# Stacked queries built by masked copies on three engines instead of a trip through HBM, and four relative terms moved ahead in TensorE's order

## The chip, the cores and the metric

The kernel is written directly in instructions for one Trainium2 chip and runs on its 8 cores, one program with other data on each. The metric is device time in microseconds of the slowest core, over one execution. The engines of a core are TensorE (PE, with PEld for its weight loads), VectorE (DVE), ScalarE (ACT), GpSimd (POOL) and SyncE (SP). Each runs its own list of instructions in order and waits on semaphores. SP, ACT and POOL can issue DMAs.

## The reference, cut to what matters

One decoder layer: self-attention with relative positions, cross-attention over a context of 1024 tokens, and a mixture of experts, each with a residual and a layer norm. The part that the change touches is the start of self-attention:

```python
Q = (q @ Wq + bq).reshape(b, s, h, d).transpose(0, 2, 1, 3)      # b 4, s 512, h 16, d 16
K = (q @ Wk + bk).reshape(b, s, h, d).transpose(0, 2, 1, 3)
scores = jnp.einsum('bhid,bhjd->bhij', Q, K) / jnp.sqrt(jnp.asarray(d, q.dtype))
rel_idx = jnp.clip(pos[None, :] - pos[:, None] + MAX_REL, 0, 2 * MAX_REL)
rel_emb = rel_table[rel_idx]
scores = scores + jnp.einsum('bhid,ijd->bhij', Q, rel_emb)
attn = jax.nn.softmax(scores, axis=-1)
```

Beside it, in the same stretch of time, the kernel normalises the context of the cross-attention and begins on its keys and values: `ctx = layer_norm(context)`, `kv = ctx @ Wkv`, keys rotated by cos and sin.

## The kernel before

**Tiling.** Each core has 256 query tokens (two tiles of 128), 512 key tokens and the 1024 context tokens of its batch element. A unit n (0 to 31) is one head and one query tile of self-attention; a pair mm is two units.

**Stacks.** To keep fp32 accuracy, queries and keys are split into a high and a low part (`q_hl`, `k_hl`: 128 partitions, part, 2 chunks, tokens). `scores(n)` (line 728) multiplies 96 rows at once: three blocks of 32 rows, (high key, high query), (low key, high query), (high key, low query). `kst` and `qst` hold these blocks (`PARTS_K`, `PARTS_Q`). A head has 16 of the 32 rows, and the other 16 are zero in `qst`. The stacked queries are made so: POOL clears `qst` (line 504), SP writes `q_hl` to a scratch tensor in HBM (line 416, two DMAs) and reads it back into `qst` in six DMAs (line 426), and PE waits for `q_in`. `kst` is filled by twelve DMAs from SBUF to SBUF (line 447, semaphore `k_in`).

**Relative terms.** `relative(n)` on PE (line 719) multiplies `qst` of the unit with the table `rel_x`, 256 or 384 columns, into the PSUM bank MISC. There is one such bank, so `relative(n)` waits until ACT has copied term n-1 to `r_sb` (line 1129, semaphore `r_done`). SP writes each pair to `scratch_r` (line 438, `relative_out`) and reads it back skewed into `bias` (line 460, `relative_in`). ACT's copies of pair mm from 2 on wait for the write of pair mm-2 (`r_out`). DVE adds the bias to the scores and takes the maximum (line 1364, `biased`), ACT takes the exponential (line 1135), PE turns it (740) and weighs the values (754).

**The table.** POOL makes `rel_x` from the table `rel` (lines 516 to 526), which SP loads as its eighth DMA (line 410). Then POOL splits the key weights (line 509).

**The context.** DVE takes the statistics of eight context tiles (line 1296) and the variance (lines 139 to 145); ACT takes log and exponential (lines 1067, 1069); DVE refines the root and makes `c_shift` (1308); ACT normalises two tiles (1077, `c_norm`), rounds weights (1073), and so on. PE turns two normalised tiles (`turn_context`, line 646), DVE applies the gain (1329), ACT rounds to `c_hi` (1081), `c_lo` follows (388), and PE computes pieces of cross keys and values (`keys(i)` line 682, `values(i)` line 705).

**PE's order.** Warm-up, Q, K, `values_self(0)`, then `keep_busy`: 6 and then 9 matmuls that only keep the engine busy (line 652), `turn_context(0)`, `values_self(1)`, `turn_context(1)`, `keys(0)`, and then (lines 782 to 802) the first seven relative terms between pieces of cross keys and values. Then `scores(0)` and a loop over units in which step n issues one or two relative terms ahead, `scores(n+1)`, pieces and turns. Each engine has its own list, written out by hand.

## Time and profile before

| | |
|---|---|
| median of 3 executions | 248.27 us (247.65, 248.27, 259.23) |
| profiled execution, its own time | 246.97 us |
| its span, slowest core (core 6) | 245.2 us |
| spans of the other cores | 238.0 to 244.9 us |
| PE / DVE / ACT / POOL busy, share of the span | 92% / 64% / 51% / 32% |

The profile is of one execution, read on its slowest core. Between the span and the time of that execution lie 1.8 us outside the first and the last instruction. A line of the timeline gives the start and the duration in us, the engine, the line of the kernel, the operation, what it writes and reads, and in brackets how long the engine sat idle before it and what released it.

### The profile page before, as it was taken

What the parts mean: (1) busy time and instruction counts of PE and PEld (TensorE: products, weight loads), DVE (VectorE), ACT (ScalarE), POOL (GpSimd) and SP (SyncE); (2) the same over time, 40 slices, a digit from 0 to 9 for tenths busy, and PEclk for the clock granted to TensorE, in tenths of its full rate; (3) what the DMA queues carried; (4) which work ended last, traced back from release to release, by engine and by line L of the source; (5) the groups of instructions that cost most, each with busy time, mean ns of one, the idle gap of its engine ahead of it and who ended that gap; (6) DMA issues with size and microseconds to landing.
All of it is one profiled execution on the core that took longest, in us unless ns stands there. A gap on an engine that the chain in (4) does not pass through costs nothing.

```text
span 245.2 us, 6283 instructions; the slowest of 8 cores (238.0 to 245.2 us)
## 1 busy us (share of the span) xinstructions
PE 224.5 (92%) x2506; PEld 172.1 (70%) x2506; DVE 158.1 (64%) x306; ACT 126.0 (51%) x248; POOL 77.7 (32%) x93
## 2 busy tenths in 40 slices
PE   6999975999998899999889999999999999989980
PEld 6678764978877578776776867776776657747760
DVE  3194842787769968415469597969785595563754
ACT  2126754998797974442447364357344540221871
POOL 6044451632275613160418523227940000000000
...
GB/s 132 232 351 171 229 149 288 209 232 206 284 210 319 204 185 0 174 0 0 3 3 3 0 3 3 24 152 128 92 147 186 59 0 3 0 57 50 3 0 43
DMA packets 17350, 27.78 MB, mean 113 GB/s; under 512 B 1733, under 2 KB 12746, under 8 KB 17066
## 3 DMA queue, kind: packets, MB, share of 16 engines
...
q14 instruction: 8, 0.07, 0.1%
...
## 4 chain that ended last, share of the span: by engine, by line
PE 71%; DMA 10%; DVE 9%; issue 5%; ACT 4%; DVEq 0%; ACTq 0%
PE ps L898 11%; PE ps L879 11%; PE ps L682 6%; PE ps L705 5%; PE ps L740 4%; DMA scratch_r<-r_sb 4%; DMA bias<-scratch_r 4%; PE ps L927 3%; PE ps L843 3%; PE ps L981 3%; PE ps L911 3%; PE ps L652 3%; PE ps L754 2%; DMA w_self<-in_Wq 2%; PE ps L997 2%
## 5 line engine op out<-in xcount | busy, mean ns | idle before, releaser
L1230 ACT ACTIVATE probs<-ps 128x1024 f32<-128x1024 f32 x32 | 31.1, 1022 | 25.7 <-PE ps L879 25.7
L1477 DVE TENSOR_SCALAR probs<-probs 128x1024 f32<-128x1024 f32 x32 | 25.1, 796 | 16.7 <-ACT probs L1230 16.7
L537 POOL TENSOR_TENSOR key<-rot_a,rot_b 128x256 f32<-128x256 f32 x16 | 14.3, 891 | 55.1 <-DVE rot_b L1347 54.8
L898 PE MATMUL ps<-probs,val 128*32 128x256 f32 x512 | 30.9, 382 | 0.5 <-DVE probs L1477 0.5
L552 POOL TENSOR_TENSOR k_l<-key,k_h 128x512 fp32r<-128x512 f32 x16 | 21.9, 1367 | 20.4 <-ACT k_h L1112 20.4
L1364 DVE CUSTOM_DVE_ANT_0 sc<-ps,bias 128x512 f32<-128x512 f32 x32 | 21.5, 683 | 9.1 <-DMA bias<-scratch_r 5.7
L879 PE MATMUL ps<-q,k_h 32*128 32x256 f32 x512 | 25.2, 290 | 0.8 <-ACT q L1197 0.7
L1135 ACT ACTIVATE probs<-sc,neg_max 128x512 f32<-128x512 f32 x32 | 23.3, 728 | 3.4 <-PE ps L740 2.6
L879 PEld LDWEIGHTS ps<-q,k_h 32*128 32x128 f32 x512 | 19.0, 185 | 6.5 <-issue 5.3
L898 PEld LDWEIGHTS ps<-probs,val 128*32 128x32 f32 x512 | 15.0, 109 | 11.2 <-DVE probs L1477 1.0
L1483 DVE TENSOR_TENSOR pairs<-probs 128x1024 f32<-128x1024 f32 x16 | 21.8, 1364 | 0.6
L740 PE MATMUL ps<-ident,probs 128*128 128x128 f32 x128 | 19.6, 276 | 2.7 <-DVE probs_t L1372 2.2
L1372 DVE COPY probs_t<-ps 128x512 f32<-128x512 f32 x21 | 14.4, 687 | 10.1 <-PE ps L740 10.0
L682 PE MATMUL ps<-c_hi,w_hi 128*128 128x256 f32 x64 | 19.9, 311 | 0.7 <-DVE c_lo L388 0.4
L740 PEld LDWEIGHTS ps<-ident,probs 128*128 128x128 f32 x128 | 14.3, 140 | 7.7 <-issue 7.1
L1129 ACT COPY r_sb<-ps 128x256 f32<-128x256 f32 (+1 forms) x32 | 13.7, 429 | 9.3 <-DMA scratch_r<-r_sb 4.7
L682 PE MATMUL ps<-c_lo,w_hi 128*128 128x256 f32 x64 | 18.5, 289 | 0.0
L682 PE MATMUL ps<-c_hi,w_lo 128*128 128x256 f32 x64 | 18.4, 288 | 0.0
L719 PE MATMUL ps<-rel_x,qst 96*128 96x256 f32 (+1 forms) x32 | 12.4, 388 | 4.2 <-ACT r_sb L1129 4.2
L682 PEld LDWEIGHTS ps<-c_hi,w_hi 128*128 128x128 f32 x64 | 12.6, 197 | 3.8 <-issue 3.6
L705 PE MATMUL ps<-w_hi,c_hi 128*128 128x512 f32 x32 | 13.7, 428 | 0.6 <-ACT val L1100 0.4
L538 POOL TENSOR_TENSOR key<-rot_a,rot_b 128x256 f32<-128x256 f32 x16 | 13.9, 872 | 0.0
...
## 6 DMA issues: line engine op xcount, KB each, us to landing
...
bias<-scratch_r SPq DMA_DIRECT2D x8, 256.0 KB, 4.4
kst<-k_hl SPq DMA_DIRECT2D x12, 128.0 KB, 5.8
...
ctx_in<-in_ctx SPq DMA_DIRECT2D x4, 256.0 KB, 10.6
...
trig<-in_trig SPq DMA_DIRECT2D x4, 256.0 KB, 6.3
```

What stands on the lines that cost most here:

```text
L552: pool.tensor_tensor(k_lo, key[:, i % 2], k_hi.bitcast(F32), ALU.subtract).then_inc(klo_done, 1)
L682: mm = pe.matmul(ps[:, keys_bank(i), part * QUARTER:(part + 1) * QUARTER], w[:, 0, c, cols], a[:, tokens, c, :], start=(c == n == part == ...
L705: mm = pe.matmul(ps[:, values_bank(i), :], a[:, t, c, :], w[:, 1, c, :], start=(c == n == 0), stop=(c == KC - 1 and n == 2))
L740: mm = pe.transpose(ps[:, PT_BANK, s * P:(s + 1) * P], probs_1[:, u % P1_RING, s * P:(s + 1) * P], ident[:])
L879: mm = pe.matmul(ps[:, h, kk_ * NQ:(kk_ + 1) * NQ], k_part[mine, 2 * g + part, t * P:(t + 1) * P], q2[mine, p % 2, part_q, part, :], start ...
L898: mm = pe.matmul(ps[h * XR:(h + 1) * XR, XO_BANK, part * NQ:(part + 1) * NQ], val[:, 2 * j + kk_, o:o + XR], probs_2[:, (2 * d + h // 2) % ...
L1135: act.activation(probs_1[:, n % P1_RING, :], sc[:, n % SC_RING, :], ACT.Exp, scale=-1.0, bias=neg_max[:, n:n + 1], accum_out=den[:, n:n + ...
L1230: act.activation(probs_2[:, b % PROBS], ps[:, 2 * a:2 * a + 2, :], ACT.Exp, scale=XD ** -0.5).then_inc(exp2_done, 1)
L1364: dve.tensor_tensor_reduce(sc[:, n % SC_RING, :], ps[:, S_BANKS[n % 2], :], bias[:, mm % 3, n % 2, :], -DH ** -0.5, BIG, ALU.add, ALU.min, ...
L1372: dve.tensor_copy(probs_t[:, quad % 2, u % 4, :], ps[:, PT_BANK, :]).then_inc(pt_dve, 1)
L1477: dve.tensor_scalar(probs_2[:, b % PROBS], probs_2[:, b % PROBS], CLIP_HI, CLIP_LO, ALU.min, ALU.max).then_inc(clip_done, 1)
L1483: dve.tensor_tensor(pairs[:, d % 2], both[:, :, 0], both[:, :, 1], ALU.add).then_inc(add2_done, 1)
```

## The change

- `qst` is no longer cleared, and its trip through `scratch_q` is gone: two writes and six reads on SP, with the waits for them.
- POOL builds `head_mask`, [128, 2], whose column a is 1 in the rows of the heads of parity a and else 0, with ten small memsets, one after another.
- `query_stack(r, j, a)`: source block j (32 partitions) of `q_hl`, times the mask column a, into block r of `qst`: 32 partitions, 512 elements. 24 such copies: ACT has 10 (`activation` with the mask as scale; high part), DVE 10 (`tensor_scalar`; 8 of them of the low part, behind both `query_rest`), POOL 4, one after another, behind `rel_x`.
- The load of `rel` moves to ACT's DMA queue, ahead of `Wv`.
- On PE, `relative(0)` to `relative(3)` stand right behind `values_self(0)`, each followed by two fill matmuls in place of six together; the nine stay. PE waits for all 24 copies and `rel_x` before them.
- On ACT, the 10 copies stand ahead of `high_keys(0)`; the copies of the terms 0 and 1 stand ahead of the logarithm of the variance, those of 2 and 3 behind the exponential and ahead of `high_keys(1)` and the first `normalise_context`.
- On DVE, the 10 copies stand ahead of the context statistics.
- The second chunk of K goes to PSUM bank 6 instead of 2 (MISC), so `keys(0)` waits for `k_lo`.
- On SP, `relative_out(0)`, `relative_out(1)` come ahead of the stacking of the keys, and `relative_in(0)`, `relative_in(1)` stand between its three groups of four DMAs.

```diff
@@ -85,7 +85,7 @@
-FILL_VALUES, FILL_STATS = 6, 9
+FILL_VALUES, FILL_STATS = 2, 9
@@ -173,7 +172,7 @@
-    PREP_Q, PREP_K, PREP_V, C_BANKS = (0, 4), (1, 2), (3, 1), (7, 0, 3, 4)
+    PREP_Q, PREP_K, PREP_V, C_BANKS = (0, 4), (1, 6), (3, 1), (7, 0, 3, 4)
@@ -299,6 +299,10 @@
+    ACT_STACKS = tuple((0, j) for j in range(P // HP)) + tuple((1, j) for j in (2,))
+    DVE_STACKS = tuple((2, j) for j in range(P // HP)) + tuple((1, j) for j in (3,))
+    POOL_STACKS = tuple((1, j) for j in (0, 1))
@@ -327,6 +331,12 @@
+    def query_stack(r, j, a):
+        rows = slice(j * HP, (j + 1) * HP)
+        return (qst[r * HP:(r + 1) * HP, :, a, :].rearrange("x (c j) n -> x j c n", j=P // HP)[:, j],
+                q_hl[rows, PARTS_Q[r]].bitcast(F32), head_mask[rows, a:a + 1])
@@ -407,24 +417,12 @@
             sp.dma_start(c_in[:, 2 * i:2 * i + 2, :], src).then_inc(ctx_in[i], 16)
-        sp.dma_start(rel, io["rel8"]).then_inc(rel_in, 16)
         sp.dma_start(stage_0[:, 0], io["xWkv"][0, 0]).then_inc(w_in[0][0], 16)
-        for c in range(KC):
-            sp.wait_ge(q_lo, c + 1)
-            sp.dma_start(scr_q[:, c * P:(c + 1) * P, :].rearrange("t p n -> p t n"), q_hl[:, :, c, :].bitcast(F32)).then_inc(qscr_out, 16)
         sp.dma_start(bv[:], io["bv"]).then_inc(bv_in, 16)
...
         sp.dma_start(trig[:, 0:1], io["trig"][:, 0:1]).then_inc(trig_in[0], 16)
-        sp.wait_ge(qscr_out, 16 * KC)
-        sp.wait_ge(q_zero, 1)
-        for r, part_q in enumerate(PARTS_Q):
-            for a in range(2):
-                r0 = r * HP + a * DH
-                src = scr_q[part_q].rearrange("(pr a d) n -> a d pr n", a=2, d=DH)[a]
-                sp.dma_start(qst[r0:r0 + DH, :, a, :].bitcast(F32), src).then_inc(q_in, 16)
-        sp.dma_start(trig[:, 1:2], io["trig"][:, 1:2]).then_inc(trig_in[1], 16)
         def relative_out(mm):
@@ -438,18 +436,7 @@
             sp.dma_start(dst, r_sb[:, mm % 2, :, first:last]).then_inc(r_out[mm % 2], 16)
-        sp.wait_ge(k_lo, KC)
-        for r, part_k in enumerate(PARTS_K):
-            if r == STACK - 1:
-                relative_out(0)
-            for j in range(P // HP):
-                dst = kst[r * HP:(r + 1) * HP].rearrange("x (c j) n -> x j c n", j=P // HP)[:, j]
-                sp.dma_start(dst.bitcast(F32), k_hl[j * HP:(j + 1) * HP, part_k].bitcast(F32)).then_inc(k_in, 16)
-        for quarter in (2, 3):
-            sp.dma_start(trig[:, quarter:quarter + 1], io["trig"][:, quarter:quarter + 1]).then_inc(trig_in[quarter], 16)
-        for mm in range(NM):
-            if mm + 1 < NM:
-                relative_out(mm + 1)
+        def relative_in(mm):
             sp.wait_ge(r_out[mm % 2], 16 * (mm // 2 + 1))
@@ -458,6 +445,29 @@
             sp.dma_start(bias[:, mm % 3, :, 0:near(2 * mm)], src).then_inc(b_in[mm % 3], 16)
+        def stack_keys(r):
+            for j in range(P // HP):
+                dst = kst[r * HP:(r + 1) * HP].rearrange("x (c j) n -> x j c n", j=P // HP)[:, j]
+                sp.dma_start(dst.bitcast(F32), k_hl[j * HP:(j + 1) * HP, PARTS_K[r]].bitcast(F32)).then_inc(k_in, 16)
+        relative_out(0)
+        sp.dma_start(trig[:, 1:2], io["trig"][:, 1:2]).then_inc(trig_in[1], 16)
+        relative_out(1)
+        sp.wait_ge(k_hi, KC)
+        stack_keys(0)
+        relative_in(0)
+        sp.wait_ge(k_lo, KC)
+        stack_keys(1)
+        relative_in(1)
+        stack_keys(2)
+        for quarter in (2, 3):
+            sp.dma_start(trig[:, quarter:quarter + 1], io["trig"][:, quarter:quarter + 1]).then_inc(trig_in[quarter], 16)
+        relative_out(2)
+        for mm in range(2, NM):
+            if mm + 1 < NM:
+                relative_out(mm + 1)
+            relative_in(mm)
             if mm in W1_BEHIND:
@@ -501,7 +511,12 @@
-        pool.memset(qst[:].bitcast(F32), 0.0).then_inc(q_zero, 1)
+        mask_link = make_link(pool, mask_done)
+        for a in range(2):
+            mask_link(pool.memset(head_mask[:, a:a + 1], float(a)))
+        for j in range(P // HP):
+            for a in range(2):
+                mask_link(pool.memset(head_mask[j * HP:j * HP + DH, a:a + 1], float(1 - a)))
@@ -526,6 +540,14 @@
+        pool.wait_ge(q_hi, KC)
+        pool.wait_ge(rel_done, 1)
+        link = make_link(pool, stacked_pool)
+        for r, j in POOL_STACKS:
+            for a in range(2):
+                dst, src, mask = query_stack(r, j, a)
+                link(pool.tensor_scalar(dst, src, mask, None, ALU.mult))
@@ -651,10 +674,24 @@
                 pe.matmul(ps[:, V_BANK, 0:NQ], ident[:], x_t[:, 0, 0, :], start=True, stop=True)
+        def relative(n):
+            qt, h = divmod(n, H)
+            first, n_cols, _ = self_r(n)
+            pe.wait_ge(r_done, n)
+            pe.matmul(ps[:, MISC, 0:n_cols - first], qst[0:ROWS, h // 2, h % 2, qt * P:(qt + 1) * P], rel_x[0:ROWS, first:n_cols],
+                      start=True, stop=True).then_inc(r_mm, 1)
         pe.wait_ge(wv_in, 16)
         values_self(0)
-        pe.wait_ge(ident_done, 2)
-        keep_busy(FILL_VALUES)
+        pe.wait_ge(stacked_act, 2 * len(ACT_STACKS))
+        pe.wait_ge(stacked_dve, 2 * len(DVE_STACKS))
+        pe.wait_ge(stacked_pool, 2 * len(POOL_STACKS))
+        pe.wait_ge(rel_done, 1)
+        for n in range(4):
+            relative(n)
+            keep_busy(FILL_VALUES)
         pe.wait_ge(c_st, CT)
@@ -779,25 +807,18 @@
             mm.then_inc(y_mm, 1)
+        pe.wait_ge(k_lo, KC)
         keys(0)
-        pe.wait_ge(q_in, 16 * 2 * STACK)
-        pe.wait_ge(rel_done, 1)
-        pe.wait_ge(k_lo, KC)
-        relative(0)
-        values(0, (0,))
-        relative(1)
-        values(0, (1,))
+        values(0)
         turn_context(2)
-        relative(2)
+        relative(4)
         values(1)
-        relative(3)
+        relative(5)
         keys(1)
         turn_context(3)
-        relative(4)
         values(2)
-        relative(5)
+        relative(6)
         values(3)
-        relative(6)
         pe.wait_ge(k_in, 16 * STACK * (P // HP))
@@ -1050,6 +1071,7 @@
         act.dma_start(w_self[:, 1], io["Wk"]).then_inc(wk_in, 16)
+        act.dma_start(rel, io["rel8"]).then_inc(rel_in, 16)
         act.dma_start(w_self[:, 2], io["Wv"]).then_inc(wv_in, 16)
@@ -1061,12 +1083,32 @@
             act.activation(k_hl[:, 0, c, :], ps[:, PREP_K[c], :], ACT.Identity, bias=bias_qk[:, 1, c:c + 1]).then_inc(k_hi, 1)
+        act.wait_ge(q_hi, KC)
+        act.wait_ge(mask_done, 2 + 2 * (P // HP))
+        for r, j in ACT_STACKS:
+            for a in range(2):
+                dst, src, mask = query_stack(r, j, a)
+                act.activation(dst, src, ACT.Identity, scale=mask).then_inc(stacked_act, 1)
         high_keys(0)
+        def relative(n):
+            first, n_cols, at = self_r(n)
+            mm = n // 2
+            if mm >= 2:
+                act.wait_ge(r_out[mm % 2], 16 * (mm // 2))
+            act.wait_ge(tails_zero, 1)
+            act.wait_ge(r_mm, n + 1)
+            act.copy(r_sb[:, mm % 2, n % 2, at:at + n_cols - first], ps[:, MISC, 0:n_cols - first]).then_inc(r_done, 1)
+        relative(0)
+        relative(1)
         act.wait_ge(cvar_done, 1)
...
         act.activation(c_rstd[:], c_log[:], ACT.Exp, scale=-0.5).then_inc(croot_done, 1)
+        relative(2)
+        relative(3)
         def split_weights(half, kv_, chunks=slice(0, KC)):
@@ -1149,20 +1182,16 @@
         high_context(1)
-        relative(0)
-        relative(1)
         normalise_context(3)
         values(0)
-        relative(2)
+        relative(4)
         values(1)
-        relative(3)
+        relative(5)
         high_context(2)
         high_context(3)
-        relative(4)
         values(2)
-        relative(5)
+        relative(6)
         values(3)
-        relative(6)
         for n in range(SELF_STEPS):
@@ -1298,6 +1327,12 @@
         query_rest(1)
+        dve.wait_ge(q_lo, KC)
+        dve.wait_ge(mask_done, 2 + 2 * (P // HP))
+        for r, j in DVE_STACKS:
+            for a in range(2):
+                dst, src, mask = query_stack(r, j, a)
+                dve.tensor_scalar(dst, src, mask, None, ALU.mult).then_inc(stacked_dve, 1)
         for i in range(CT // 2):
```

## Rows read from the trace of the kernel before

**Rows 1.** Chain that ended last, in order of time: start us, us, what.
```profile
36.26 5.34 DMA scratch_r<-r_sb
...
41.62 4.26 DMA bias<-scratch_r
```
**Rows 2.** Timeline, PE, 15 to 46 us.
```profile
15.23 6.64 PE L652 MATMUL ps<-xT,ident 128*128 128x256 f32 x30
...
24.87 0.36 PE L682 MATMUL ps<-c_hi,w_hi 128*128 128x256 f32 x1 [0.40 <-DVE c_lo L388]
...
35.37 0.38 PE L719 MATMUL ps<-rel_x,qst 96*128 96x256 f32 x1 [1.33 <-ACT r_sb L1129]
...
37.16 0.40 PE L728 MATMUL ps<-kst,qst 96*128 96x512 f32 x1
...
40.16 0.39 PE L719 MATMUL ps<-rel_x,qst 96*128 96x256 f32 x1 [2.60 <-ACT r_sb L1129]
...
45.67 0.40 PE L728 MATMUL ps<-kst,qst 96*128 96x512 f32 x1
```
**Rows 3.** Stretches: from:to, length, busy of PE, PEld, DVE, ACT, POOL, clock, DMA.
```profile
41.00:42.00 1.00, 0.91 (x4) 0.91 (x5) 0.81 (x4) 0.25 (x2) 0.00 (x0) 0.50 0.49 96
...
45.00:46.00 1.00, 1.00 (x7) 0.82 (x6) 1.00 (x3) 1.00 (x4) 0.00 (x0) 1.00 0.99 297
...
60.00:65.00 5.00, 5.00 (x61) 4.25 (x61) 3.29 (x9) 4.30 (x11) 2.67 (x3) 1.00 0.86 232
```
**Rows 4.** Timeline, the engines other than PE, 1 to 40 us.
```profile
1.65 0.45 ACTq L1053 DMA_DIRECT2D w_self<-in_Wv  x1
...
10.61 0.48 DVE L1287 SCALAR_TENSOR_TENSOR q_hl<-ps,vectors,q_hl 128x256 fp32r<-128x256 f32 x1 [1.07 <-ACT q_hl L1059]
...
12.58 2.72 DVE L1296 BATCH_NORM_STATS2 c_stats<-ctx_in 128x6 f32<-128x256 f32 x8 [1.49 <-DMA ctx_in<-in_ctx]
...
15.12 1.15 POOL L516 TENSOR_SCALAR attn_wo<-attn_wo 128x256 f32<-128x256 f32 x1 [10.19 <-DMA attn_wo<-in_rel]
...
16.34 0.17 DVE L145 SCALAR_TENSOR_TENSOR c_var<-c_work 128x8 f32<-128x8 f32 x1
...
16.90 0.67 ACT L1062 ACTIVATE k_hl<-ps,vectors 128x512 fp32r<-128x512 f32 x1
...
18.30 1.09 ACT L1077 ACTIVATE ctx_in<-ctx_in,c_shift,c_rstd 128x256 f32<-128x256 f32 x2 [0.73 <-DVE c_shift L1308]
...
18.75 0.28 POOL L526 CAST rel_x<-rel_x 96x127 fp32r<-96x127 f32 x1
...
39.74 0.37 ACT L1129 COPY r_sb<-ps 128x256 f32<-128x256 f32 x1 [1.91 <-DMA scratch_r<-r_sb]
```
**Rows 5.** Groups by line, POOL, 0 to 70 us: busy, mean ns, idle before.
```profile
L552 POOL TENSOR_TENSOR k_l<-key,k_h 128x512 fp32r<-128x512 f32 x5 | 6.4, 1285 | 6.1 <-ACT k_h L1112 6.1
L537 POOL TENSOR_TENSOR key<-rot_a,rot_b 128x256 f32<-128x256 f32 x6 | 4.4, 736 | 18.8 <-DVE rot_b L1347 18.7
...
L516 POOL TENSOR_SCALAR attn_wo<-attn_wo 128x256 f32<-128x256 f32 x1 | 1.1, 1147 | 10.2 <-DMA attn_wo<-in_rel 10.2
L524 POOL CAST rel_x<-attn_wo 32x256 fp32r<-32x256 f32 x2 | 0.8, 406 | 0.1
```
**Rows 6.** The same view, POOL, 150 to 240 us.
```profile
L537 POOL TENSOR_TENSOR key<-rot_a,rot_b 128x256 f32<-128x256 f32 x2 | 2.2, 1109 | 9.9 <-DVE rot_b L1347 9.9
```
**Rows 7.** Groups by line and shape, ACT and DVE, the whole span.
```profile
L1112 ACT CAST k_h<-key 128x512 fp32r<-128x512 f32 x16 | 9.9, 616 | 2.2 <-POOL key L538 2.2
...
L1477 DVE TENSOR_SCALAR probs<-probs 128x1024 f32<-128x1024 f32 x32 | 25.1, 796 | 16.7 <-ACT probs L1230 16.7
```
**Rows 8.** DMA issues: count, KB each, median us from issue to landing.
```profile
kst<-k_hl SPq DMA_DIRECT2D x12, 128.0 KB, 5.8
...
w_self<-in_Wk ACTq DMA_DIRECT2D x1, 256.0 KB, 7.6
w_self<-in_Wv ACTq DMA_DIRECT2D x1, 256.0 KB, 9.6
```

More of the change, by code:

```diff
@@ L164, in scratch @@
         return nc.dram_tensor(f"scratch_{name}", shape, F32, kind="Internal").ap()
-    scr_q = scratch("q", (2, D, NQ))
     scr_r = scratch("r", (R_PLACES, 2, P * RW + SKEW_PAD))
@@ L189, in decoder_layer @@
     bias_qk, gains = vectors[:, 0:2], vectors[:, 2:6]
+    head_mask = m.sb("head_mask", [P, 2])
     neg_max, den, rden = (m.sb(n, [P, N]) for n in ("neg_max", "den", "rden"))
@@ L267, in decoder_layer @@
     trig_in = [m.sem(f"trig_in{quarter}") for quarter in range(CS // QUARTER)]
-    ident_done, q_zero, consts, o_clear, tails_zero, moe_zero, eps_done = m.sems(
-        "ident_done q_zero consts o_clear tails_zero moe_zero eps_done")
-    k_mm, q_mm, v_mm, k_hi, k_lo, q_hi, q_lo, v_done, qscr_out, k_in, q_in = m.sems(
-        "k_mm q_mm v_mm k_hi k_lo q_hi q_lo v_done qscr_out k_in q_in")
+    ident_done, mask_done, consts, o_clear, tails_zero, moe_zero, eps_done = m.sems(
+        "ident_done mask_done consts o_clear tails_zero moe_zero eps_done")
+    k_mm, q_mm, v_mm, k_hi, k_lo, q_hi, q_lo, v_done, k_in, stacked_act, stacked_dve, stacked_pool = m.sems(
+        "k_mm q_mm v_mm k_hi k_lo q_hi q_lo v_done k_in stacked_act stacked_dve stacked_pool")
     rel_link, rel_done, r_mm, r_done = m.sems("rel_link rel_done r_mm r_done")
@@ L545, in low_key @@
                 pool.wait_ge(k_in, 16 * STACK * (P // HP))
-                pool.wait_ge(qscr_out, 16 * KC)
+                pool.wait_ge(stacked_act, 2 * len(ACT_STACKS))
+                pool.wait_ge(stacked_dve, 2 * len(DVE_STACKS))
                 pool.wait_ge(v_mm, 2)
@@ L711, in pieces @@
                 (keys if what == "keys" else values)(i, (CHUNKS.index(chunk),))
-        def relative(n):
-            qt, h = divmod(n, H)
-            first, n_cols, _ = self_r(n)
-            pe.wait_ge(r_done, n)
-            pe.matmul(ps[:, MISC, 0:n_cols - first], qst[0:ROWS, h // 2, h % 2, qt * P:(qt + 1) * P], rel_x[0:ROWS, first:n_cols],
-                      start=True, stop=True).then_inc(r_mm, 1)
         def scores(n):
@@ L1106, in high_key @@
                 act.wait_ge(k_in, 16 * STACK * (P // HP))
-                act.wait_ge(qscr_out, 16 * KC)
+                act.wait_ge(stacked_dve, 2 * len(DVE_STACKS))
+                act.wait_ge(stacked_pool, 2 * len(POOL_STACKS))
                 act.wait_ge(v_mm, 2)
@@ L1119, in pieces @@
                     values(i)
-        def relative(n):
-            first, n_cols, at = self_r(n)
-            mm = n // 2
-            if mm >= 2:
-                act.wait_ge(r_out[mm % 2], 16 * (mm // 2))
-            act.wait_ge(tails_zero, 1)
-            act.wait_ge(r_mm, n + 1)
-            act.copy(r_sb[:, mm % 2, n % 2, at:at + n_cols - first], ps[:, MISC, 0:n_cols - first]).then_inc(r_done, 1)
         def unnormalised(n):
```

1 line of the change is left out of this document (removed).

## Prediction, made before the changed kernel was timed

> **What bounds the kernel now.** I read the page first: the table above has its span of 245.2 us and PE busy for 92% of it. Then the stretches of the self-attention loop: from 60 to 65 us PE is busy all the time [rows 3]. There, and in most of what follows, work that reaches PE later ends later. So the question is when the loop gets going, and a shift of its start counts in full at the end. The chain of waits in order of time shows what sets that start before: it runs over the write of a relative pair to scratch and its reading back, 5.34 and 4.26 us [rows 1]. The timeline of PE shows the same as stalls: 1.33 us ahead of the term at 35.37, and 2.60 us of idle ahead of the term at 40.16, after `scores(0)` at 37.16 [rows 2]. The ACT copy that releases it had itself waited 1.91 us for the scratch write of pair 1 [rows 4]. After this idle time the clock is granted at 0.50 of 2.4 GHz (1.2 GHz) in the stretch from 41, and at 1.00 again in that from 45 [rows 3]. `scores(4)` starts at 45.67 [rows 2]. I take it as the mark, because from there on the lists of both kernels are alike.
>
> The stretch ahead of it has slack: 15 fill matmuls (30 records) take 6.64 us from 15.23 to 21.87, 0.443 us each, and `keys(0)` follows 3.0 us after them, at 24.87 [rows 2]. The normalised context was ready at 18.30 + 1.09 = 19.4 [rows 4]. The change puts its work into this hole. Call T the moment when the last masked copy is done and PE may start `relative(0)`.
>
> **When is T.** PE waits for three engines and `rel_x`.
>
> ACT: its last `q_hl` is done when DVE's line at 10.61 begins, which waited for it [rows 4]; free at 10.6. A 128x512 cast from SBUF takes 0.616 [rows 7]; a copy has 512 elements too and a pointer scale more, so I take 0.65. Ten of them: 17.1. Then `high_keys(0)`, 0.67 [rows 4]: 17.8.
>
> DVE: free at 10.61 + 0.48 = 11.1. No row has 512 elements of a `tensor_scalar` from SBUF. 1024 take 0.796 [rows 7], so 512 lie between 0.40 and 0.80; 0.60 taken. Ten: 17.1 (15.1 to 19.1). The statistics, 2.72 [rows 4], end at 19.8, and the variance 1.2 later (it ended at 16.51, the statistics at 15.30 [rows 4]): 21.0.
>
> POOL: the masks replace a 3.5 us clearing and are hidden in the wait for the table. `rel` takes the place of `Wv` in the queue. `Wv` was issued at 1.65 [rows 4] and landed 9.6 later, at 11.2; `Wk`, issued ahead of it, landed 7.6 after its own issue, so before 9.3 [rows 8]. `rel` is half as large and lands between them; 10.2 taken. From the first table instruction to the end of the last went 18.75 + 0.28 - 15.12 = 3.9 us [rows 4]: 14.1. Then four linked `tensor_scalar` of 512 elements, which no row shows. Below: the cast of 256 in 0.406, so 0.65 with its fixed part counted once. Above: the only `tensor_scalar`, 256 elements with two operations in 1.147, which is 2.1 for 512 if both operations are always paid [rows 5]. The same 1.147 is also 512 element operations, and a `tensor_tensor` of 512 takes 1.285 [rows 5]; I take 1.2, plus 0.07 for each link: 14.1 + 5.1 = 19.2. Against DVE's two-input or fast work POOL gets slower: the same rotation takes 0.736 in the first 70 us and 1.109 beside the clipping of the cross-attention [rows 5, 6]. DVE's copies cover POOL's work from 11.1 to 17.1. Were it all slowed as much, that is up to 2 us; I take 0.5. POOL is last: **T = 19.7**, bounds 17.1 (ACT and DVE then decide) and 22.9, or 24.9 with the whole contention.
>
> On this contention the Trainium skill (GPSIMD Engine Reference, Specifications) says that GpSimd shares its SBUF interfaces with VectorE and contends with it in a two-port mode or with two SBUF inputs. The rows above agree. Were the rule applied in full to all of DVE's copies, T would be 21.2 and the time 1.5 us above my forecast.
>
> **From T to the mark.** Warm, each of the terms 0 to 3 costs 0.12 us of PE and two fills of 0.443, so 1.0 us; the ACT copy (0.4 us behind the product, 0.37 long [rows 4]) is hidden in it. `relative(3)` stands at T + 3.0 and is followed by 11 fills, 4.9 us: they end at T + 8.0. The context is ready sooner: the copy of term 1 ends at T + 1.8 = 21.5, the variance at 21.0 is covered, the root and `c_shift` need 1.8 (16.51 to 18.30 [rows 4]), the copy of term 3 ends at T + 3.8, `high_keys(1)` takes it to T + 4.5, the first normalisation to T + 5.6. So the fills, not the context, set `turn_context(0)`, and `keys(0)` starts 3.0 later: T + 11.0. POOL's split of the key weights, behind `w_hi`, ends by T + 9 and is covered.
>
> Cold: PE has nothing between 15.2 and 19.7, 4.5 us. Before, 2.6 us of idle and one more gap led to a granted clock of 0.50 [rows 2, 3]. I expect the same here, and as before some 3.4 us at the low clock (it lay between the two rows of the stretches). Fills then take 0.89, and 1.7 us are lost: `keys(0)` at T + 12.7 = 32.4.
>
> From `keys(0)` to `scores(0)` went 12.3 us [rows 2]. The stall of 1.33 goes (copies 4 and 5 now stand ahead of the late `high_context`), and terms 0 to 3 with their small waits are 0.9: 10.1. `relative(7)` then waits about 0.7 for the copy of term 6, which stands behind two `high_context` and `values(2)` on ACT, and no longer for a scratch write, issued 10 us earlier. From `relative(7)` to `scores(4)` went 5.5 us [rows 2], partly at the half clock; ACT's list is nearly full there, so I credit 0.3. So the mark lies 16.0 behind `keys(0)` (bounds 14.7, if the low clock cost its full 1.6, and 16.5): the change breaks even where `keys(0)` starts at 45.67 - 16.0 = 29.7.
>
> SP: `relative_out(1)` is issued near T + 5.5, the twelve key DMAs, 0.66 us of issuing each, and two reads fill T + 6.2 to T + 15; the last lands 5.8 later [rows 8], at 40.5, with `scores(0)` at 42.5. Hidden, by 2 us. Behind them `relative_out(3)` waits for term 7, as before.
>
> **The sum.** 19.7 + 12.7 - 29.7 = +2.7 us; against the profiled execution's 246.97 that is 249.7. The median shown is 248.27, 1.3 above that execution, and the three executions that lie together (246.97, 247.65, 248.27) have a mean of 247.6. On that base it is 250.3, and with 0.3 for the other cores, whose slowest decides, **250.6**.
>
> **The rivals.**
> 1. *POOL's copies are cheap.* At the rate of the cast POOL ends at 14.1 + 2.9 = 17.0, ACT and DVE decide, T = 17.1, PE idles 1.9 us, which is short against the idle time that lowered the clock before. `keys(0)` at 28.1, or 28.4 with ACT's `high_keys(0)` in the way: -1.3 us, 246.3. This ends on the other side; it decides below T = 18.7 with a full clock, below 17.0 with the low one. For it: the cast rows; against it: L516 is almost three times as dear for the same 256 elements [rows 5]. For one-input work the Trainium skill (GPSIMD Engine Reference, Engine selection) calls GpSimd roughly line-rate, which is this rival. Chance 0.23.
> 2. *As forecast, but the clock stays at 1.00.* 19.7 + 11.0 - 29.7 = +1.0: 248.6 to 249. Chance 0.18.
> 3. *POOL's copies cost two operations.* T = 14.1 + 8.7 = 22.8, clock low: +5.8, 253.5. Chance 0.15.
> 4. *The scratch path was the real bound beyond the mark.* Eight DMAs less, and bias reads that come ahead of need, would give the whole 2.9 us of stall, the 1.6 of low clock, and shorter DMA waits later: -5 or more, 242.5. Against it: PE is full at 60 to 65 [rows 3], and the later pairs wait for the same things as before. Chance 0.07.
> 5. *Nothing moves*: `keys(0)` is late by just the stall that goes, T at 18.7 with a full clock or 17.0 with the low one, and the trip through HBM only changes its place in the lists. 247.6. Chance 0.03.
>
> **How the numbers follow.** My forecast has 0.34. 2% of the time is 5 us, about what a measurement of this kernel tells from no change. Faster by that: rival 4, 0.07. Slower: most of rival 3 and the contended end of the forecast, 0.19. The rest 0.74. The range leaves out rival 4 and the far end of rival 3: 246.0 to 254.5. The forecast's own range is 249 to 253.
>
> **What would show it.** Right: four POOL copies near 1.2 us each and last of the 24; PE idle of 4 us behind `values_self(0)`; a stretch at 0.50 near 19 to 23 us; the 11 fills in front of `turn_context(0)` with ACT's normalisation already done; no waits for `scratch_r` ahead of `scores(4)`. Wrong: POOL copies of 0.65 or 2.1; an ACT or DVE copy last; `keys(0)` ahead of 29.7; a first `biased` that waits for `bias` or `kst`; a stall that grows after 46 us.

## The result and the profile after

The changed kernel took 252.96 us (median of six executions, 250.12 to 268.22) beside 248.22 us for the kernel before, a ratio of 1.0271 [1.0182, 1.036]. Timed once more, against other executions of the kernel before (`e5_changed_third`), it came to 1.020 [1.0144, 1.0257]. The ratios leave out the executions, of either kernel, in which the cores of one die ran at a lower granted clock than the others and the time was some per cent longer; the medians do not. The change made the kernel slower by 2 to 3%. The forecast was slower by 1%: the sign was right and the size was not.

The page's head gives the spans. The slowest core went from 245.2 us to 248.0, but the fastest went from 238.0 to 243.9. The mean over the eight cores is 241.4 before and 245.9 after.

```profile
span 248.0 us, 6317 instructions; the slowest of 8 cores (243.9 to 248.0 us)
...
PE 225.2 (91%) x2508; PEld 172.2 (69%) x2510; DVE 163.8 (66%) x316; ACT 132.5 (53%) x258; POOL 82.2 (33%) x106
```

The groups by line and shape give the price of one masked copy on each engine (busy us, mean ns of one, idle before). POOL's is the row that the kernel before didn't have. It took 1.58 us for the 512 elements of each of 32 partitions, where the forecast took 1.2.

```profile
L549 POOL TENSOR_SCALAR qst<-q_hl,head_mask 32x512 fp32r<-32x512 f32 x4 | 6.3, 1582 | 0.5 <-POOL rel_x L540 0.2
L1335 DVE TENSOR_SCALAR qst<-q_hl,head_mask 32x512 fp32r<-32x512 f32 x10 | 5.6, 598 | 0.2
L1091 ACT ACTIVATE qst<-q_hl,head_mask 32x512 fp32r<-32x512 f32 x10 | 6.6, 711 | 0.1
```

The timeline of core 6, the slowest (start, us, engine, line, what; in brackets the idle time before and what ended it):

```profile
8.15 6.75 ACT L1091 ACTIVATE qst<-q_hl,head_mask 32x512 fp32r<-32x512 f32 x10
...
8.53 1.40 POOL L530 TENSOR_SCALAR attn_wo<-attn_wo 128x256 f32<-128x256 f32 x1 [5.66 <-DMA attn_wo<-in_rel]
8.68 5.74 DVE L1335 TENSOR_SCALAR qst<-q_hl,head_mask 32x512 fp32r<-32x512 f32 x10
...
13.38 6.61 POOL L549 TENSOR_SCALAR qst<-q_hl,head_mask 32x512 fp32r<-32x512 f32 x4 [0.17 <-POOL rel_x L540]
...
20.20 0.55 PE L683 MATMUL ps<-rel_x,qst 96*128 96x256 f32 x1 [5.89 <-issue]
...
21.90 0.78 PE L683 MATMUL ps<-rel_x,qst 96*128 96x256 f32 x1
...
25.74 0.73 PE L683 MATMUL ps<-rel_x,qst 96*128 96x256 f32 x1
26.32 4.91 PE L675 MATMUL ps<-xT,ident 128*128 128x256 f32 x22
27.42 1.09 ACT L1119 ACTIVATE ctx_in<-ctx_in,c_shift,c_rstd 128x256 f32<-128x256 f32 x2
31.07 0.60 PE L669 MATMUL ps<-ident,ctx_in 128*128 128x128 f32 x4
34.23 0.36 PE L719 MATMUL ps<-c_hi,w_hi 128*128 128x256 f32 x1 [0.39 <-DVE c_lo L398]
44.50 0.39 PE L756 MATMUL ps<-kst,qst 96*128 96x512 f32 x1
50.42 0.39 PE L756 MATMUL ps<-kst,qst 96*128 96x512 f32 x1
```

ACT is done with its copies at 14.90, DVE at 14.42, POOL at 19.99. PE stood idle for 5.89 us (4.5 forecast), and then starts `relative(0)` at 20.20. The context is normalised at 27.42 + 1.09 = 28.51, yet PE turns it only at 31.07, when the 22 records (11 fills) of L675 have passed. `keys(0)` follows at 34.23 and the mark, `scores(4)`, at 50.42, against 24.87 and 45.67 before [rows 2].

The stretches of core 6 (from:to, length, busy of PE, PEld, DVE, ACT, POOL, granted clock, DMA) show the price of the idle time beyond itself:

```profile
16.00:18.00 2.00, 0.00 (x0) 0.00 (x0) 1.93 (x10) 0.00 (x0) 1.91 (x2) 1.00 0.36 115
18.00:20.00 2.00, 0.00 (x0) 0.00 (x0) 1.18 (x4) 0.00 (x0) 1.90 (x2) 0.87 0.00 0
20.00:22.00 2.00, 1.80 (x6) 1.56 (x6) 0.00 (x0) 0.37 (x1) 0.00 (x0) 0.50 0.00 0
22.00:24.00 2.00, 2.00 (x8) 1.64 (x6) 0.41 (x3) 0.69 (x3) 0.00 (x0) 0.50 0.00 0
24.00:26.00 2.00, 2.00 (x7) 1.64 (x6) 0.26 (x2) 0.37 (x1) 0.00 (x0) 0.50 1.06 306
26.00:28.00 2.00, 2.00 (x10) 1.72 (x10) 0.43 (x1) 1.43 (x4) 0.00 (x0) 0.92 0.13 45
```

The clock is at 0.50 of 2.4 GHz (1.2 GHz) from before 20 until about 26 us, 6.8 us in all. All four terms 0 to 3 and the fills between them run in it, 1.85 us apart on average, where the forecast had 1.0 apart at the full clock.

**All eight cores.** The same marks on each core, the last column being the shift of the mark:

| core | first term | `keys(0)` | `scores(4)` after | `scores(4)` before | shift |
|---|---|---|---|---|---|
| 0 | 21.55 | 34.88 | 50.80 | 44.60 | 6.20 |
| 1 | 20.85 | 33.55 | 49.45 | 43.40 | 6.05 |
| 2 | 20.15 | 33.33 | 49.26 | 46.97 | 2.29 |
| 3 | 21.64 | 35.74 | 51.65 | 43.43 | 8.22 |
| 4 | 20.53 | 34.50 | 50.42 | 44.02 | 6.40 |
| 5 | 20.74 | 33.32 | 49.22 | 47.12 | 2.10 |
| 6 | 20.20 | 34.23 | 50.42 | 45.67 | 4.75 |
| 7 | 21.04 | 34.32 | 50.81 | 43.13 | 7.68 |
| mean | 20.84 | 34.23 | 50.25 | 44.79 | 5.46 |

Before, cores 2, 5 and 6 were late at the mark, and they were the three slowest (spans 244.6, 244.9 and 245.2). On cores 2 and 5 the granted clock was at 0.50 for 6.8 us ahead of the mark; these are stretches of core 2:

```profile
42.00:44.00 2.00, 2.00 (x10) 1.90 (x10) 0.09 (x2) 1.93 (x6) 0.17 (x1) 0.50 0.88 295
44.00:46.00 2.00, 2.00 (x9) 1.83 (x9) 1.36 (x4) 1.68 (x5) 1.12 (x1) 0.50 0.87 259
```

On core 6, as on four others, the low clock lasted 3.4 us, and core 0 had none. Core 6 was late because its `keys(0)` came at 24.87, 0.8 behind the mean of 24.06; from there to the mark it took 20.80 us, the mean 20.73. After, every core is late, and the low clock in the new hole lasted 6.8 us on six cores, 3.4 on core 1 and 10.2 on core 3. So the mean shift of 5.46 us, 2.2% of the time, is a better guide to the ratio than the 4.75 of core 6. In the executions whose times enter the ratios, the mean of the eight spans was 246.4 in both sets of the changed kernel (three and six executions) and 241.2 over 27 of the kernel before: 5.2 us, 2.2%.

### The profile page after: what moved, and what is told of

Same layout as the page of the kernel before. It is cut to its first block, busy times and chain, and to the rows that moved or that the text cites. A ratio compares the mean times of both kernels' runs of the same rounds, so it can differ in the third digit from the quotient of the medians.

```text
span 248.0 us, 6317 instructions; the slowest of 8 cores (243.9 to 248.0 us)
## 1 busy us (share of the span) xinstructions
PE 225.2 (91%) x2508; PEld 172.2 (69%) x2510; DVE 163.8 (66%) x316; ACT 132.5 (53%) x258; POOL 82.2 (33%) x106
## 4 chain that ended last, share of the span: by engine, by line
PE 75%; ACT 7%; DVE 7%; issue 5%; DMA 4%; DVEq 0%; POOL 0%; ACTq 0%; POOLq 0%
PE ps L919 11%; PE ps L900 11%; PE ps L719 7%; PE ps L742 6%; PE ps L768 5%; PE ps L675 4%; DMA scratch_r<-r_sb 4%; PE ps L948 3%; PE ps L864 3%; PE ps L782 3%; ACT qst L1091 3%; PE ps L1002 3%; PE ps L932 3%; PE ps L756 2%; PE ps L1018 2%
## 5 line engine op out<-in xcount | busy, mean ns | idle before, releaser
L919 PEld LDWEIGHTS ps<-probs,val 128*32 128x32 f32 x512 | 15.0, 109 | 11.2 <-DVE probs L1512 1.0
L719 PE MATMUL ps<-c_hi,w_hi 128*128 128x256 f32 x64 | 19.4, 304 | 0.7 <-DVE c_lo L398 0.4
L683 PE MATMUL ps<-rel_x,qst 96*128 96x256 f32 (+1 forms) x32 | 13.8, 432 | 6.7 <-issue 5.9
L719 PE MATMUL ps<-c_lo,w_hi 128*128 128x256 f32 x64 | 18.0, 282 | 0.0
L719 PEld LDWEIGHTS ps<-c_hi,w_hi 128*128 128x128 f32 x64 | 12.1, 189 | 3.8 <-issue 3.6
## 6 DMA issues: line engine op xcount, KB each, us to landing
ctx_in<-in_ctx SPq DMA_DIRECT2D x4, 256.0 KB, 10.2
```

The costliest lines, as they stand in the source:

```text
L719: mm = pe.matmul(ps[:, keys_bank(i), part * QUARTER:(part + 1) * QUARTER], w[:, 0, c, cols], a[:, tokens, c, :], start=(c == n == part == ...
L919: mm = pe.matmul(ps[h * XR:(h + 1) * XR, XO_BANK, part * NQ:(part + 1) * NQ], val[:, 2 * j + kk_, o:o + XR], probs_2[:, (2 * d + h // 2) % ...
```

## The experiments

In the table, the marks are means over the eight cores of the profiled execution, and the ratio is to the kernel before.

| run | ratio [95%] | first term | `keys(0)` | `scores(4)` | shift |
|---|---|---|---|---|---|
| before | 1 | 25.72 | 24.06 | 44.79 | 0 |
| the change | 1.0271 [1.0182, 1.036] | 20.84 | 34.23 | 50.25 | +5.46 |
| `e5_changed_third` | 1.020 [1.0144, 1.0257] | 21.31 | 34.66 | 50.57 | +5.78 |
| `e1_fill_hole` | 1.0248 [1.0151, 1.0344] | 21.50 | 32.78 | 48.82 | +4.03 |
| `e6_fill_hole_again` | 1.0125 [1.0057, 1.0193] | 21.03 | 32.11 | 48.27 | +3.48 |
| `e7_fewer_fills` | 1.015 [1.0084, 1.0216] | 21.02 | 32.70 | 48.85 | +4.06 |
| `e2_no_pool_copies` | 1.0033 [0.9992, 1.0074] | 16.62 | 28.20 | 44.64 | -0.15 |
| `e3_copies_old_order` | 1.0064 [1.0012, 1.0115] | 27.53 | 26.02 | 46.02 | +1.23 |
| `e9_no_pool_old_order` | 1.0014 [0.996, 1.0068] | 28.04 | 26.54 | 47.05 | +2.26 |
| `e4_trim` | 0.9971 [0.9927, 1.0015] | 17.17 | 27.30 | 44.47 | -0.32 |
| `e8_keys_first` | 0.9866 [0.9783, 0.9949] | 17.34 | 26.95 | 44.11 | -0.68 |
| `e10_keys_first_again` | 0.9911 [0.9849, 0.9972] | 17.15 | 26.79 | 44.09 | -0.70 |
| `e11_keys_first_3` | 0.9886 [0.9813, 0.9958] | 16.87 | 26.72 | 43.35 | -1.44 |

### The changed kernel again, with the hole filled, and without POOL's copies

The three reasons to be told apart: POOL's copies set the first term, the low clock stretches what follows, and the fills ahead of the turned context hold PE up after that.

> The changed kernel again, unedited, on the same chip as the three edits below, as their base. In its profile the mark scores(4) came at 49.2 to 51.7 us on all eight cores, and before the change at 43.1 to 47.1: the slowest core before was one of the three with the longest stall, so a prediction read from it alone shows +4.7 where the other cores lose 5 to 8. Theory (late context, on every core): 1.5 to 3% slower than before, mark again near 50. Rival (the difference between the runs is chance in the clock of single cores): the ratio falls within 1% of 1.00.

This run has no ratio, as only one of its executions (248.96 us) could enter one; its marks repeat those of the change, 34.02 at `keys(0)` and 50.00 at `scores(4)`.

`e1_fill_hole` puts 13 fills between `values_self(0)` and the wait for the copies:

```diff
         values_self(0)
+        keep_busy(13)
         pe.wait_ge(stacked_act, 2 * len(ACT_STACKS))
```

> 13 fill matmuls more between values_self(0) and the wait for the copies, 5.8 us, in which TensorE idled 5.9 us; nothing else. Theory (the idle hole lowers the clock, and the four terms and first fills then run at half of it): granted clock 1.00 from 14 to 31 us, the terms 0 to 3 stand 1.0 apart instead of 1.9, keys(0) 11.0 behind the last copy instead of 14.0; 3 us less than the changed kernel, ratio to before about 1.01. Rival A (the context or the key weights are the later wait, so the clock only hides in front of them): at most 1 us less. Rival B (more load on TensorE ahead makes the clock fall later): no gain.

The kernel stayed slower, 1.0248 from three executions, and not at the 1.01 expected; the mark came 1.43 us earlier. On cores 1 to 7 `keys(0)` stands 11.1 us behind the first term (11.2 at most), where the forecast had 11.0 for a full clock. On core 0, where PE still idled for 1.89 us, it stands 12.7 behind.

`e2_no_pool_copies` gives POOL's four copies to ACT and DVE, twelve each, and keeps the rest of the change:

```diff
-    ... ACT_STACKS: row block 1, j in (2,)    DVE_STACKS: j in (3,)
+    ... ACT_STACKS: row block 1, j in (0, 2)  DVE_STACKS: j in (1, 3)
-    POOL_STACKS = tuple((1, j) for j in (0, 1))
+    POOL_STACKS = ()
```

> The four masked copies of GpSimd (1.65 us each, last to end, at 20.0) go to ScalarE and VectorE, two each; nothing else. Theory (GpSimd sets T): T falls from 20.2 to about 16.5 (12 copies of 0.675 from 8.15 on ScalarE), the hole shrinks to 2.2 us and the clock stays at 1.00; the variance comes 1.2 us later, at 19.8, and then sets the terms 2 and 3; fills end near 25.6 and keys(0) starts at 28.6 instead of 34.2. 4 to 6 us less than the changed kernel, within 1% of before. Rival (the load of VectorE and ScalarE is the real price: the statistics and the normalisation slip further): keys(0) not before 32, at most 2 us less.

This one edit takes the whole loss away. PE of core 6:

```profile
16.64 0.38 PE L683 MATMUL ps<-rel_x,qst 96*128 96x256 f32 x1 [1.20 <-ACT qst L1090]
...
19.64 0.38 PE L683 MATMUL ps<-rel_x,qst 96*128 96x256 f32 x1
19.86 4.91 PE L675 MATMUL ps<-xT,ident 128*128 128x256 f32 x22
24.61 0.60 PE L669 MATMUL ps<-ident,ctx_in 128*128 128x128 f32 x4
...
27.77 0.35 PE L718 MATMUL ps<-c_hi,w_hi 128*128 128x256 f32 x1 [0.39 <-DVE c_lo L398]
```

The first term waits 1.20 us and for ACT's copy, terms 0 to 3 lie 1.0 apart, and `keys(0)` is 11.1 us behind the first of them. The clock was expected to stay up, and on six cores it did; on cores 5 and 7, after idle times of 2.6 us, it was low for 3.4 us, and `keys(0)` came 12.5 and 12.7 behind. A copy on DVE takes 0.54 us on average here. So four copies on POOL, 6.6 us of that engine, cost the kernel about 5.6 us at the mark; on the two other engines the same copies cost two more each.

### Copies on chip, the order as before

`e3_copies_old_order` keeps all 24 copies, POOL's too, but puts the terms, the key stacks and the fills back into their old places.

```diff
-        for n in range(4):
-            relative(n)
-            keep_busy(FILL_VALUES)
+        keep_busy(FILL_VALUES)     # FILL_VALUES back at 6
...
         keys(0)
+        pe.wait_ge(stacked_pool, 2 * len(POOL_STACKS))   # and the other waits
+        relative(0)
+        values(0, (0,))
```

> One part alone: the queries are stacked by the masked copies, with rel on ScalarE's queue, but the relative terms, their copies, the scratch writes and reads, the fills (6 and 9) and the bank of K stand in the order of the kernel before. Theory (the price is the order: four terms, each behind the last one's copy, ahead of the context): the 15 fills cover the copies, T = 20.2 comes ahead of relative(0), keys(0) at 24.5 to 25.5 as before, and the time is that of before within 1%, or up to 0.6% less, since eight DMAs are gone and the first scratch write lands sooner. Rival (the 24 copies themselves are the price, by delaying statistics and weights): keys(0) at 27 or later, 1% slower or more. Rival (the trip through HBM was the bound): 2% faster.

With the first term behind `keys(0)`, nothing waits for POOL's copies any more. The mark came 1.23 us late, and the time 0.6%. This rest belongs to the copies on the other engines. The ten copies on DVE stand ahead of the context statistics, and core 0 shows what follows:

```profile
18.31 4.15 PE L670 MATMUL ps<-xT,ident 128*128 128x256 f32 x18 [1.39 <-DVE c_stats L1323]
23.18 2.37 POOL L519 TENSOR_TENSOR w_lo<-stage,w_hi 128x1024 fp32r<-128x1024 f32 x1 [3.78 <-ACT w_hi L1109]
24.62 1.48 DVE L398 TENSOR_TENSOR c_lo<-ctx_in,c_hi 128x512 fp32r<-128x512 f32 x1
26.24 0.35 PE L708 MATMUL ps<-c_hi,w_hi 128*128 128x256 f32 x1 [1.18 <-DVE c_lo L398]
```

PE waits for the statistics ahead of the nine fills, and the context is turned at 22.24 on average instead of 20.90. On five cores `keys(0)` then came 3.9 to 4.1 us behind the turn instead of 3.2: POOL's split of the key weights, `w_lo`, runs beside DVE's `c_lo`, which takes 1.48 us here and 0.69 before. POOL's copies did not hold `w_lo` up, since POOL idled ahead of it, for 3.78 us on four cores and 0.46 on the others, until ACT had made `w_hi`. So it takes both, four copies on POOL and terms in front of the context that wait for them, to lose the 5.5 us: without the first nothing is lost (`e2`), and without the second 1.2 us are, which are not POOL's.

### The change a third time, and the two losses behind the hole

> The changed kernel, unedited, once more, because too few undisturbed executions gave a ratio the last time. Theory (every core reaches scores(4) 2 to 8 us later, and the slowest core is the one that counts): ratio to before 1.02 to 1.03. Rival (chance in the clock): 1.00 to 1.01.

> The kernel with 13 fill matmuls in the hole ahead of the copies' wait, again with more rounds. Its profile had the full clock and keys(0) 11.0 behind the first term on seven cores, instead of 12.9 to 14.1, but a ratio of 1.025. Theory (the low clock is worth 1.5 to 2.5 us at keys(0) and as much at the end): 1.5 to 2.5 us less than the changed kernel on the same chip, ratio to before 1.012 to 1.02. Rival (what is gained at keys(0) is given back: activity in the hole costs clock later): the ratios of both are alike within 0.4%.

Run together, the change came to 1.020 and the one with the hole filled to 1.0125; the intervals overlap, and the mean spans behind them are 246.4 and 244.6 us. Core 6 with the hole filled:

```profile
18.00:22.00 4.00, 3.23 (x15) 2.50 (x14) 1.75 (x9) 0.00 (x0) 3.81 (x3) 1.00 0.00 1
22.00:26.00 4.00, 3.48 (x18) 3.15 (x19) 0.67 (x4) 1.51 (x6) 0.28 (x1) 1.00 0.17 63
```

The clock stays at 1.00, on all eight cores, through the stretches where it was 0.50. The first term comes about where it did (21.03), and the mark is 2.3 us earlier than in `e5_changed_third`. That is the part of the loss that belongs to the clock, between a third and a half; 3.5 us stay.

`e7_fewer_fills` sets `FILL_STATS` from 9 to 3, so that 5 fills instead of 11 stand between term 3 and the turned context:

```diff
-FILL_VALUES, FILL_STATS = 2, 9
+FILL_VALUES, FILL_STATS = 2, 3
```

> The changed kernel with 3 instead of 9 fills ahead of turn_context(0). There the context was normalised at 28.5 on core 6 and the turn started at 31.1. Theory (the fills set the turn): the turn at 28.5, keys(0) near 32, set by the low key weights (29.59 + 2.36), 2.2 us less than the changed kernel. Rival (the clock is still low then and the fills are what raises it: without them the turn and the pieces run at half of it): under 1 us less.

The fills did hold the turn: it moved from 31.08 to 28.61, by 2.5 us. `keys(0)` moved by 1.5 alone, since DVE's `c_lo` comes next, beside POOL's `w_lo`:

```profile
30.58 2.38 POOL L524 TENSOR_TENSOR w_lo<-stage,w_hi 128x1024 fp32r<-128x1024 f32 x1 [9.16 <-ACT w_hi L1115]
31.97 1.54 DVE L398 TENSOR_TENSOR c_lo<-ctx_in,c_hi 128x512 fp32r<-128x512 f32 x1
33.65 0.36 PE L719 MATMUL ps<-c_hi,w_hi 128*128 128x256 f32 x1 [1.28 <-DVE c_lo L398]
```

POOL's `w_lo` ends at 32.96, DVE's `c_lo`, 1.54 us long beside it, at 33.51, and `keys(0)` starts at 33.65. POOL had idled for 9.16 us until ACT's `w_hi` was there, so its own copies are not what makes `w_lo` late.

### Towards a version that beats both

`e4_trim` is `e2` with `FILL_STATS` at 4 and 3 fills in the hole.

> No copies on GpSimd as in e2, 4 fills instead of 9 ahead of turn_context(0), and 3 fills in the hole. In e2 the context was normalised at 22.0 on core 6 and turn_context(0) started at 24.6, behind the fills. Theory (the fills, not the context, set the turn): turn_context(0) at 22.1 to 22.4, keys(0) at 25.5 (then set by the low key weights, which end 2.4 us behind 23.15), the mark at 42 to 43, and 2 us less than e2: ratio to before 0.993 to 0.998. Rival A (with fewer fills the clock falls in the stages behind): no gain over e2. Rival B (the key stacks, read at scores(0), are late next): keys(0) early but scores(0) waits for k_in, gain under 1 us.

The turned context came 1.5 us earlier than in `e2`, `keys(0)` 0.9, the mark 0.2. Core 5 shows where the rest went:

```profile
40.17 0.79 PE L757 MATMUL ps<-kst,qst 96*128 96x512 f32 x1 [3.40 <-DMA kst<-k_hl]
```

`keys(0)` stood at 26.34 there, and `scores(0)` waited 3.40 us for a stacked key. The reads of relative pairs 0 and 1 stand between the key stacks in SP's list. On this core they did not wait, and each cost SP 0.5 us; but the twelve key stacks took this long from issue to landing, and the last of them was issued at 29.6, 10.6 us ahead of `scores(0)`:

```profile
DMA to landing us min/median/max: 4.5/6.3/10.5
```

`e8_keys_first` puts the two reads behind all key stacks, and has 6 fills in the hole instead of 3:

```diff
         stack_keys(0)
-        relative_in(0)
         sp.wait_ge(k_lo, KC)
         stack_keys(1)
-        relative_in(1)
         stack_keys(2)
+        relative_in(0)
+        relative_in(1)
```

> e4_trim with two edits: 6 fills in the hole instead of 3, and the reads of the first two relative pairs moved behind all twelve key stacks on SyncE's queue. In e4 one core (5) had keys(0) at 26.3 and yet scores(0) at 40.2: TensorE waited 3.4 us for a key stack, and four of the eight cores began with the low clock. Theory (the key stacks are the next bound, and T's hole still lowers the clock on some cores): the last key stack is issued 1 us sooner, scores(0) follows keys(0) by 10.3 on all but one core, the mean of scores(4) over the cores falls from 44.5 to 43.5, ratio to before 0.993. Rival (bias is then late: the first biased waits for the read of pair 0): scores(0) early, mark unchanged, ratio 0.997 as e4.

`scores(0)` now stands 10.27 us behind `keys(0)` on all eight cores, where `e4_trim` had up to 13.8. The last key stack is issued 1.1 us sooner against `keys(0)` on average, and no key stack takes more than 4.4 us to land (4.5 to 10.5 was the longest on each core of `e4_trim`). The ratio is 0.9866, from two executions.

The mark gained less than `scores(0)`: 0.4 us against 1.0 from `e4_trim`, where 1.0 was expected. Core 5 shows a wait of the kernel before:

```profile
40.90 0.37 ACT L1103 COPY r_sb<-ps 128x256 f32<-128x256 f32 x1 [1.65 <-DMA scratch_r<-r_sb]
41.33 0.58 PE L684 MATMUL ps<-rel_x,qst 96*128 96x256 f32 x1 [0.87 <-ACT r_sb L1103]
```

ACT waits for a scratch write of relative terms, and the next term waits for ACT. On five of the eight cores ACT waited so, for 0.9 to 1.95 us, and on cores 4 and 5 the clock was low for 3.4 and 6.8 us after it. With an earlier start, the trip of the relative terms through HBM becomes a bound again.

`e9_no_pool_old_order` has no POOL copies and the order of before. If the trip of the queries through scratch alone was the loss before, it should gain.

> e3 (masked copies, order of before) with GpSimd's four copies given to ScalarE and VectorE. e3 was 1.2 us behind at scores(4) on the mean of its cores, 0.6% in time. Theory (there the low key weights, which GpSimd splits behind its copies, start keys(0) 3.9 us behind the turn instead of 3.15): keys(0) 3.2 behind the turn again, mean mark 45.0 to 45.5, ratio 1.00 to 1.003. Rival (the later statistics of VectorE are the price; two copies more make them 1.1 us later): mean mark at 46 or later, ratio 1.006 or more.

It did not: 1.0014. But it is no clean test of the trip. The twelve copies on DVE stand ahead of the statistics, PE waited for these on every core, by up to 2.3 us, and turned the context at 23.11 on average, 2.2 later than before. The mark came 2.26 late, about this delay. So the rival written down for this run, that the later statistics are the price, has its mark (46 or later) but not its ratio (1.006 or more). The mean span of the profiled execution is 1.4 us longer than before and that of the executions behind the ratio 0.6; why the mark's delay shrinks so far stays open.

`e10_keys_first_again` is `e8` once more, `e11_keys_first_3` has 3 fills in the hole instead of 6.

> e8 again, unedited: its ratio of 0.987 had an interval of 1.7% and its mean mark of 44.1 speaks for 0.995 only. Theory (the mark tells the time, 0.7 us ahead of before): ratio 0.993 to 0.998. Rival (something behind the mark is faster as well): below 0.990 again.

> e4 with the reads of pairs 0 and 1 behind the key stacks alone, 3 fills in the hole as in e4. It parts the two edits of e8. Theory (the fills in the hole keep the clock, the order of SyncE removes the wait for the key stacks): scores(0) 10.3 behind keys(0) on nearly all cores, but the terms 0 to 3 on some cores 1.4 us longer at the low clock; 0.3% behind e8. Rival (only the order of SyncE counts): as e8.

They came to 0.9911 and 0.9886, with a median of 244.13 us for the latter. The three runs with the keys first are 0.9 to 1.3% faster than the kernel before, from two, five and four executions, and all three intervals lie below 1. Their marks came only 0.7 to 1.4 us earlier, 0.3 to 0.6%. In the profiled executions the mean spans are 241.4, 241.3 and 239.7 us against 241.4 before, so these show little or no gain behind the mark. Over the executions behind the ratios they are 239.8 to 240.2 against 241.9, and the kernel before had 240.4 and 241.1 in the two other sets. So most of the gain of some 1% stands on the executions without a profile, and where it lies was not found. `e11_keys_first_3` differs from `e4_trim` (0.9971) in SP's order alone, and their intervals overlap. The number of fills in the hole made no difference that these runs resolve. With 3 fills, core 3 still saw the low clock (its terms 0 to 3 took 4.3 us instead of 3.0).

## Why the forecast had the sign and not the size

**Where the error lies.** On the means of the eight cores the forecast's own steps add up like this:

| step | forecast | measured | error |
|---|---|---|---|
| T, read as the start of the first term | 19.7 | 20.84 | +1.14 |
| T to `keys(0)` | 12.7 | 13.39 | +0.69 |
| `keys(0)` to `scores(4)` | 16.0 | 16.02 | +0.02 |
| the mark before | 45.67 | 44.79 | +0.88 |
| shift of the mark | +2.7 | +5.46 | +2.73 |

**T, and the size of POOL's copy.** The mechanism held: POOL ends last of the three, alone, by 5 us. The step that failed is "I take 1.2". On the eight cores the first POOL copy starts at 13.98 on average, 14.1 forecast. The four take 6.64 us to the end, against 5.1 and 0.5 for contention, and the first term starts 0.2 behind the last. The measured 1.58 (1.57 to 1.63 on the cores) lies between the two bounds, near the middle between 1.2 and the 2.1 for two operations. So rival 3 has most of its time (253.5, measured 252.96 and 251.06) but not its mechanism: T came 1.1 late and not 3.1, and the rest lies in the other rows of the table. The work ahead of the copies had two errors that cancel: the `rel` table landed at 9.26 on average, not 10.2, and the chain from it took 4.7 us, not 3.9. In that chain the first instruction took 1.40 us on core 6 beside DVE's copies (1.15 to 1.65 on the cores), and 1.147 before [rows 5].

The term for contention had the wrong engine. Core 1 is the one where DVE copied beside most of POOL's copies:

```profile
13.16 0.47 DVE L1335 TENSOR_SCALAR qst<-q_hl,head_mask 32x512 fp32r<-32x512 f32 x1
...
13.95 1.64 POOL L549 TENSOR_SCALAR qst<-q_hl,head_mask 32x512 fp32r<-32x512 f32 x1 [0.17 <-POOL rel_x L540]
14.06 0.90 DVE L1335 TENSOR_SCALAR qst<-q_hl,head_mask 32x512 fp32r<-32x512 f32 x1
15.00 0.87 DVE L1335 TENSOR_SCALAR qst<-q_hl,head_mask 32x512 fp32r<-32x512 f32 x1
```

POOL's copies took 1.61 to 1.64 us there while DVE copied, and 1.55 once it had stopped. DVE's took 0.84 to 0.90 beside them, and 0.47 to 0.50 ahead of them. So POOL lost 0.06 us a copy, and DVE nearly doubled; as DVE was not last, this cost T nothing.

The Trainium skill (GPSIMD Engine Reference, Engine selection) calls one-input work on GpSimd roughly line-rate beside VectorE. The trace disagrees for this operation: 1.55 us on POOL against 0.47 on DVE for the same 512 elements when the other engine does not copy, 3.3 times as long. That was rival 1, and it fell.

Its other half, that T then falls to 17.1, where ACT and DVE end, looks borne out by the 16.62 of `e2`, but the number is in part luck. The forecast let ACT start its copies at 10.6, read from core 6, whose queries came late in that execution; they started at 8.9 on average after the change, and 8.5 in `e2`. There ACT had twelve copies and not ten, 0.675 us apart.

**From T to `keys(0)`.** The idle hole, the low clock, the fills that outlast the context, and the way from the fills to `keys(0)` (3.0 forecast, 3.16 from the turn) all held. At the full clock the distance is 11.0 as forecast (`e1`, `e6`: 32.11 - 21.03 = 11.08). The step that failed is "as before some 3.4 us at the low clock": it stayed for 6.8 us on core 6. Against the 11.08 of `e6` the loss is 13.39 - 11.08 = 2.3 us on average and 14.03 - 11.08 = 2.95 on core 6, where 1.7 was forecast. On the eight cores it stayed for 3.4 to 10.2 us. The 3.4 of before was read from one core; cores 2 and 5 of that execution had 6.8 us, and core 0 none. Rival 2, the clock staying up, fell as a forecast, but the price it put on the clock (1.7) is of the size that filling the hole gave back (2.3 at the mark).

**From `keys(0)` to the mark.** 16.02 against 16.0. No term ahead of `scores(4)` waits for scratch on six cores; on cores 6 and 7 ACT waits 0.18 and 0.47 us for it just ahead of the mark. The first biased scores wait for PE alone. The key stacks were hidden on this kernel. Rivals 4 and 5 fell with it. No run without the trip of the queries gained the 5 us of rival 4; the most was 1.3% (`e8`), with other edits beside. `e9` (1.0014) would be the test of the trip alone, but for its later statistics.

**The break-even.** The other failed step is "the change breaks even where `keys(0)` starts at 45.67 - 16.0 = 29.7", together with the "0.3 for the other cores". Core 6 was one of the three late cores of before: its queries came late, and with them `keys(0)`, while its way from there to the mark was that of the mean. That lateness was taken for a property of the kernel. On the mean mark of 44.79 the break-even is 28.8, and the forecast would have been +3.6 us, 1.5%. That the slowest of eight is timed doesn't save the reading: which cores are late differs from execution to execution, and the mean span moved by the same 5.2 us. What spread is left narrowed only a little, from 3.1 us between slowest and mean (27 executions before) to 2.7 (nine after).

**A late start counts in full.** Nearly. The shift was 5.46 at the mark and 5.2 at the transpose near 210 us (209.59 to 214.76 on average). At the end of these two executions it was 4.4 (mean spans 241.4 and 245.9), and in the mean span of the executions behind the ratios 5.2. What closed the last 0.8 us in the profiled pair was not looked for.

**Each run by its shift.** Shifts of +5.5, +5.8, +3.5, +4.1, +1.2, -0.15, -0.3 and -0.7 us went with ratios of 1.027, 1.020, 1.0125, 1.015, 1.006, 1.003, 0.997 and 0.987 to 0.991. One us at the mark is about 0.4% of the time, as 1 in 248 should be. Off that line lie `e1` (few executions), `e9`, and the three with the keys first, which gained more than their marks.

**Not tried.** ACT's `w_hi` ahead of its copies, so that POOL's split of the key weights ends before DVE's `c_lo`, which would let `e7`'s fills go further. The context statistics ahead of DVE's copies in the order of before, which would test the trip of the queries by itself. And why the low clock lasted 6.8 us on six cores here and 3.4 on five before: the terms came as single small products with spaced fills, but no run separates this from the length of the idle time before them.
